# A split-precision recurrent kernel: the triangular inverse's closing steps and the products that use it move to other places in the engines' queues

**Profile.** The page is one execution under the profiler, slowest core; times in us unless marked ns, Lnnn a source line. Parts: engine busy times, 40 slices in busy tenths (PEclk is TensorE's granted clock), DMA queues, the critical chain, the costliest instruction groups (busy, mean ns, idle before and its releaser), DMA issues.

```text
span 1208.9 us, 21458 instructions
## 1 busy us (share of the span) xinstructions
PE 1180.8 (98%) x7016; PEld 1024.2 (85%) x7016; DVE 900.8 (75%) x1859; ACT 681.0 (56%) x1466; POOL 578.1 (48%) x629
## 2 busy tenths in 40 slices
PE   6899999999999999999999999999999999999998
PEld 5788888888888888888888888888888888888886
DVE  8867877778877678777678777787777787777864
ACT  6655555554556555556555565555565555655553
POOL 2644445535444545455454545354554445553534
PEclk9999999999999999999999999999999999999999
DMA  5111110111101111101111001111011111011000
GB/s 194 36 44 54 44 53 18 46 49 51 44 21 49 43 52 43 52 17 52 43 52 43 34 35 43 52 43 52 17 52 43 52 43 45 25 43 52 26 36 35
DMA packets 29795, 55.37 MB, mean 46 GB/s; under 512 B 2384, under 2 KB 3024, under 8 KB 29776
## 3 DMA queue, kind: packets, MB, share of 16 engines
q1 hardware_dynamic: 28800, 54.53, 12.4%
q10 hardware_dynamic: 976, 0.60, 0.2%
HBM read 38.35 MB, written 16.78 MB: 46 GB/s over the span
## 4 chain that ended last, share of the span: by engine, by line
PE 84%; ACT 10%; issue 3%; DVE 2%; POOL 0%; POOLq 0%; ACTq 0%; DVEq 0%
PE f_ps L1222 53%; PE y_ps L1222 8%; PE s_ps L1460 6%; PE a_ps L1222 4%; PE x_ps L1399 4%; ACT mix L528 3%; ACT xnT_hi L528 2%; PE f_ps L1256 2%; PE b_ps L1429 2%; PE a_ps L1394 1%; ACT actT_hi L661 1%; ACT s_hi L528 1%; ACT turn L528 1%; PE b_ps L1366 1%; PE a_ps L1366 1%
## 5 line engine op out<-in xcount | busy, mean ns | idle before, releaser
L1005 DVE TENSOR_TENSOR ypick<-x_ps,pick 128x256 f32<-128x256 f32 x192 | 81.2, 423 | 229.5 <-PE x_ps L1399 225.7
L528 ACT ACTIVATE turn<-a_ps 128x256 f32<-128x256 f32 x192 | 72.4, 377 | 189.7 <-PE a_ps L1394 189.7
L419 POOL TENSOR_TENSOR v_lo<-v,v_hi 128x512 fp32r<-128x512 f32 x64 | 82.5, 1288 | 202.1 <-ACT v_hi L528 202.1
L434 POOL TENSOR_TENSOR actT_lo<-act,actT_hi 128x512 fp32r<-128x512 f32 x64 | 91.7, 1434 | 162.1 <-ACT actT_hi L661 160.9
L1222 PE MATMUL f_ps<-xkT_hi,wfk_lo 128*128 128x256 f32 x512 | 151.5, 296 | 0.0
L1222 PE MATMUL f_ps<-xkT_lo,wfk_hi 128*128 128x256 f32 x512 | 144.6, 282 | 0.0
L1222 PE MATMUL f_ps<-xkT_hi,wfk_hi 128*128 128x256 f32 x512 | 144.4, 282 | 0.0
L440 POOL TENSOR_TENSOR o<-o,g 128x512 f32<-128x512 f32 x62 | 85.7, 1383 | 98.3 <-DVE o L1056 98.3
L916 DVE SCALAR_TENSOR_TENSOR mix<-xt,rest_mu,mix 128x256 f32<-128x256 f32 x128 | 117.7, 960 | 0.7 <-ACT mix L528 0.7
L1222 PE MATMUL f_ps<-wr_hi,xrT_lo 128*128 128x512 f32 x256 | 112.6, 440 | 0.0
L1222 PE MATMUL f_ps<-wv_hi,xnT_lo 128*128 128x512 f32 x256 | 108.0, 422 | 1.0
(11 more groups left out here) (206 smaller groups left out, 3464.7 us busy)
## 6 DMA issues: line engine op xcount, KB each, us to landing
x_in<-x SPq DMA_DIRECT2D x32, 512.0 KB, 3.3
x_res<-x SPq DMA_DIRECT2D x32, 512.0 KB, 4.2
out<-o SPq DMA_DIRECT2D x64, 256.0 KB, 2.0
stage<-Wv_t SPq DMA_DIRECT2D x2, 512.0 KB, 7.6
g<-Wfk_t SPq DMA_DIRECT2D x2, 512.0 KB, 10.8
x_res<-Wfv_t SPq DMA_DIRECT2D x2, 512.0 KB, 13.9
gate_r<-Wr_t SPq DMA_DIRECT2D x1, 512.0 KB, 11.8
o<-Wr_t SPq DMA_DIRECT2D x1, 512.0 KB, 12.7
```

The source lines that it names most:

```text
L419: nc.gpsimd.tensor_tensor(v[t.par][1][:, j], v32, v[t.par][0][:, j].bitcast(F32), ALU.subtract).then_inc(v_lo, 1)
L434: nc.gpsimd.tensor_tensor(actT[1][:, half], act32[:, half], actT[0][:, half].bitcast(F32), ALU.subtract).then_inc(act_lo, 1)
L528: return nc.scalar.activation(out_, in_, ACT.Copy, **kw)
L1005: V.tensor_tensor(ypick, x_ps[:, 0:C].unsqueeze(1).to_broadcast([P, 2, C]), pick[:, i - 1], ALU.mult).then_inc(picked, 1)
```

**Timings so far.**

- time, median of 3 runs: 1209.21 us (1208.23 to 1211.0)
- profiled execution: 1210.76 us, span 1208.9 us
- TensorE matmul (PE) busy: 1180.8 us, 98%
- VectorE (DVE) busy: 900.8 us, 75%
- ScalarE (ACT) busy: 681.0 us, 56%
- GpSimd (POOL) busy: 578.1 us, 48%
- TensorE's clock, mean over the span: 0.997 of full speed
- chain that ended last: PE 84%, ACT 10%, issue 3%, DVE 2%

**Reference program.**

```python
def step(W, qkv):
    q_t, k_t, v_t = qkv
    y_t = einsum('bds,bs->bd', W, q_t)
    err = einsum('bds,bs->bd', W, k_t) - v_t
    return W - 0.01 * err[:, :, None] * k_t[:, None, :], y_t

xn = layernorm(x)
h  = layernorm(xn) * gamma + beta          # keys, values, queries: h @ Wk.T + bk, ...
s  = xn + y                                # y: the scan over the rows
xr, xk = (mu * xn + (1 - mu) * previous_row(xn) for mu in (mu_r, mu_k))
g  = silu(sigmoid(xr @ W_r.T) * (square(relu(xk @ W_k.T)) @ W_v.T))
out = x + s * g
```

**Change tried.** On TensorE the last `double_blocks` of the tile before moves behind `kq_by_rows`, `inverse_transposed` moves in front of `kq_transposes` and takes another quarter of the bank `b_ps` (two waits fall away), and `outputs_and_keys`, `through_keys`, `s_and_y` and the doubling steps of the tile move to other places. ScalarE's and VectorE's queues are reordered with them. No operation is added or removed. `first_step` is not changed, `last_step` is changed in the same way as `step` (its part of the diff is left out here).

```diff
@@ -626,7 +626,7 @@
                     act.wait_ge(bg_mm, p.nth(1, 0))
                 copy(inv[0][:, 1], ypick[:, 1], scale=-LR)
                 act.wait_ge(yT_mm, p.nth(1, 1))
-                copy(inv[0][:, 0], b_ps[:, 0:C], scale=-LR).then_inc(t_hi, 1)
+                copy(inv[0][:, 0], b_ps[:, 3 * C:4 * C], scale=-LR).then_inc(t_hi, 1)
 
             def bg_high(p):
                 act.wait_ge(bg_mm, p.nth(1, 1))
@@ -677,28 +677,28 @@
                 p, n = t + -1, t + 1
                 if main:
                     kq_copy(t)
-                if prev:
-                    t_high(p)
-                if main:
                     kqT_copy(t, 0)
                     kqT_copy(t, 1)
                 if prev:
+                    t_high(p)
+                if main:
+                    v_high(t, 0)
+                if prev:
                     bg_high(p)
                 if main:
-                    v_high(t, 0)
                     at_high(t)
-                if prev:
-                    qg_high(p)
-                if main:
                     v_high(t, 1)
                     turned_blocks(t, 1)
+                if prev:
+                    qg_high(p)
                 if nxt:
                     transposed(n, 0)
-                if prev:
-                    s_high(p, 0)
                 if main:
                     relu(t, 0)
                     turned_blocks(t, 2)
+                if prev:
+                    s_high(p, 0)
+                if main:
                     squared(t, 0)
                 if nxt:
                     transposed(n, 1)
@@ -712,8 +712,8 @@
                 if nxt:
                     xn_high(n)
                 if main:
+                    turned_blocks(t, 4)
                     squared(t, 1)
-                    turned_blocks(t, 4)
                 if nxt:
                     key_high(n, 0)
                 if main:
@@ -1013,7 +1013,7 @@
 
             def t_low(p):
                 dve.wait_ge(t_hi, p.nth(1, 1))
-                for j, whole in ((1, ypick[:, 1]), (0, b_ps[:, 0:C])):
+                for j, whole in ((1, ypick[:, 1]), (0, b_ps[:, 3 * C:4 * C])):
                     last = V.scalar_tensor_tensor(inv[1][:, j], whole, -LR, inv[0][:, j].bitcast(F32),
                                                   ALU.mult, ALU.subtract)
                 last.then_inc(t_lo, 1)
@@ -1068,34 +1068,32 @@
                 p, n = t + -1, t + 1
                 if nxt and not begun:
                     stats(n)
+                if main and not begun:
+                    kq_rows(t)
                 if prev:
                     inverse_done(p)
                 if main and not begun:
-                    kq_rows(t)
-                if prev:
+                    v_rows(t, 0)
+                if nxt:
+                    carry_over(n)
+                if prev:
+                    xn_rebuilt(p, 0)
                     t_low(p)
-                if main and not begun:
-                    v_rows(t, 0)
-                if nxt:
-                    carry_over(n)
-                if prev:
-                    xn_rebuilt(p, 0)
                 if nxt and not begun:
                     normalise(n)
-                if prev:
-                    bg_low(p)
                 if main and not begun:
                     masked(t)
+                if prev:
+                    bg_low(p)
+                if main:
+                    pick_factors(t, 1)
+                if main and not begun:
                     v_rows(t, 1)
-                if main:
-                    pick_factors(t, 1)
                 if begun:
                     stats(n)
                     gate_mix(t, 0)
                     gate_mix(t, 1)
                     pick_factors(t, 2)
-                if prev:
-                    qg_low(p)
                 if main:
                     gate_low(t, 0)
                     gate_low(t, 1)
@@ -1106,6 +1104,8 @@
                 if main and not begun:
                     pick_factors(t, 2)
                 if prev:
+                    qg_low(p)
+                if prev:
                     s_low(p, 0)
                     y_added(p, 0)
                 if main:
@@ -1129,10 +1129,10 @@
                     pick_factors(t, 6)
                 if nxt:
                     key_low(n, 0)
+                if main:
+                    gated_mix(t, 0)
+                if nxt:
                     key_low(n, 1)
-                if main:
-                    gated_mix(t, 0)
-                if nxt:
                     gate_mix(n, 0)
                     gate_mix(n, 1)
                 if main:
@@ -1356,8 +1356,6 @@
                 if j == 0:
                     pe.wait_ge(kn_lo, t.nth(1, 1))
                     pe.wait_ge(qn_lo, t.nth(1, 1))
-                    if not (isinstance(t.pair, int) and t.off < 1):
-                        pe.wait_ge(t_lo, t.nth(1, 0))
                 dst = (b_ps, a_ps)[j]
                 rows = ak[t.par][:, j].bitcast(F32)
                 sources = [rows[:, 4 * DS:6 * DS], rows[:, 6 * DS:8 * DS]]
@@ -1401,9 +1399,7 @@
 
             def inverse_transposed(p):
                 pe.wait_ge(t_done, p.nth(1, 1))
-                if not (isinstance(p.pair, int) and p.off < 1):
-                    pe.wait_ge(qg_lo, p.nth(1, 0))
-                nc.tensor.transpose(b_ps[:, 0:C], ypick[:, 0], ident).then_inc(yT_mm, 1)
+                nc.tensor.transpose(b_ps[:, 3 * C:4 * C], ypick[:, 0], ident).then_inc(yT_mm, 1)
 
             def outputs_and_keys(p):
 
@@ -1533,59 +1529,58 @@
                 p, n = t + -1, t + 1
                 if main:
                     kq(t)
-                if prev:
-                    double_blocks(p, LEVELS)
-                if main:
                     v_half(t, 0, 0)
                     kq_by_rows(t)
                 if prev:
-                    inverse_transposed(p)
+                    double_blocks(p, LEVELS)
                 if main:
                     v_half(t, 0, 1)
                     v_half(t, 1, 0)
+                if prev:
+                    inverse_transposed(p)
+                if main:
                     kq_transposes(t, 0)
                     kq_transposes(t, 1)
-                if prev:
-                    outputs_and_keys(p)
-                if main:
                     v_half(t, 1, 1)
                     products(t)
+                if prev:
+                    outputs_and_keys(p)
+                if main:
                     k_half(t, 0, 0)
-                if prev:
-                    through_keys(p)
-                if main:
                     first_blocks(t)
                     k_half(t, 0, 1)
                     couple_blocks(t, 1)
                 if nxt:
                     xn_transposes(n, 0)
                 if prev:
-                    s_and_y(p, 0)
+                    through_keys(p)
                 if main:
                     double_blocks(t, 1)
                     k_half(t, 1, 0)
                     couple_blocks(t, 2)
                 if nxt:
                     xn_transposes(n, 1)
-                if main:
+                if prev:
+                    s_and_y(p, 0)
+                if main:
+                    double_blocks(t, 2)
                     k_half(t, 1, 1)
-                    double_blocks(t, 2)
+                    couple_blocks(t, 3)
                 if prev:
                     s_and_y(p, 1)
                 if main:
-                    couple_blocks(t, 3)
+                    double_blocks(t, 3)
                     r_half(t, 0, 0)
-                    double_blocks(t, 3)
+                    couple_blocks(t, 4)
                     r_half(t, 0, 1)
-                    couple_blocks(t, 4)
+                    double_blocks(t, 4)
                     r_half(t, 1, 0)
-                    double_blocks(t, 4)
+                    couple_blocks(t, 5)
                     r_half(t, 1, 1)
-                    couple_blocks(t, 5)
+                    double_blocks(t, 5)
                     kv_half(t, 0, 0)
-                    double_blocks(t, 5)
+                    couple_blocks(t, 6)
                     kv_half(t, 0, 1)
-                    couple_blocks(t, 6)
                     kv_half(t, 1, 0)
                     kv_half(t, 1, 1)
```

More of the change, by code:

```diff
@@ L679, in step @@
                     kq_copy(t)
+                    kqT_copy(t, 0)
+                    kqT_copy(t, 1)
                 if prev:
@@ L682, in step @@
                 if main:
-                    kqT_copy(t, 0)
-                    kqT_copy(t, 1)
+                    v_high(t, 0)
                 if prev:
@@ L687, in step @@
                 if main:
-                    v_high(t, 0)
                     at_high(t)
+                    v_high(t, 1)
+                    turned_blocks(t, 1)
                 if prev:
                     qg_high(p)
-                if main:
-                    v_high(t, 1)
-                    turned_blocks(t, 1)
                 if nxt:
```

(46 more changed lines are left out.)

**Effect.** Change in run time: +4.7%.

The changed kernel takes 1266.88 us (median of 4 runs, 1264.89 to 1268.5) against 1209.81 us of the kernel before: a ratio of 1.0472, with a 95% interval of [1.0451, 1.0493]. That is 57.1 us more, or 1.90 us in each of the 30 steps that the change reorders in full.

What follows compares the result with a forecast made beforehand. TensorE, busy 98% of the span, was taken to bound the kernel, so only queue order counts. About 1.8 us added less 0.7 removed, some 1 us a tile, 30 times, gave 30 us: 1237 us, range 1208 to 1262.

Steps and rivals of the forecast that it cites:

- The stall before the second key product: TensorE, second key product: waits while ScalarE makes two copies one after the other, hidden only by a doubling; 1.2 to 1.5 us a tile.
- What the change adds in all: Added waits of TensorE, before the second key product and the next tile's transpositions: about 1.8 us a tile.
- the second value rows: VectorE: they move behind the first pick (0.75 us), and the next tile's transpositions wait for them; 0.2 to 0.6 us.
- What the change gives back: Waits of TensorE removed at the gate rows, the last sum and the transposition: together 0.5 to 0.75 us a tile.
- moving ScalarE's copy for the fourth block step ahead of the squaring: Gate rows: TensorE no longer waits for a ScalarE copy standing after other work; some 0.4 us a tile.
- the closing sum and the transposition: TensorE: the sum no longer stands alone between large products, the transposition no longer waits for it; 0.1 to 0.35 us a tile.
- The strongest way to the other side: Copies hidden, or stall replacing a later VectorE wait: only removed waits count, about 1195 us; chance of over 0.2% faster 0.13.

**Why the prediction was right in the direction and wrong in the size.**

**The main cause.** The change puts two waits into TensorE's queue in each of 30 steps. TensorE waits for ScalarE before the second key product, which costs 1.20 us, and for VectorE's masks before the first block step, which costs 0.94 us, out of 2.60 us lost a tile. With only the order of two copies on ScalarE swapped the kernel took 1228.5 us; with only VectorE's normalising ahead of the inverse's low parts 1228.2 us; with both 1193.0 us, against 1266.9 us changed and 1209.8 us before. So 73.9 us hang on these two orders, more than the 57.1 us by which the change made the kernel slower.

**The stall before the second key product: right.** The prediction said that two copies of ScalarE, one after the other, would stand between the products through the keys and the next key product, and cost 1.2 to 1.5 us a tile. Measured 1.20 us in the trace and 1.28 us by the run that swapped the copies. One reading behind it was loose: of the 5 us that hid the two copies in the kernel before, only the copy of the products through the keys had all. The copy of the transposed rows began at 625.19 us and ended at 625.79, 1.6 us ahead of the key product at 627.43.

**What the change adds in all: wrong, by a term that was missing.** The prediction summed up about 1.8 us added a tile; the trace has 2.60. The step that failed is that it put the wait for VectorE's masks, before the first block step, at nothing without a reason. For VectorE it named only the second value rows, which moved behind the first pick (0.2 to 0.6 us forecast; 0.28 us in the trace). It did not go through VectorE's queue ahead of the masks. The low parts of the inverse stood ahead of normalising in the kernel before too, but ScalarE had made the high parts early, 4.3 us into the tile, and VectorE did not wait. Now the low parts stand just in front of normalising and wait 1.21 us for ScalarE, which ends the high parts only 7.9 us into the tile, after the copies of the transposed keys. Normalising thus starts late, meets GpSimd's low part of the values, and takes 1.97 us instead of 1.00. The masks start 1.6 us after their products have left TensorE's queue, and TensorE loses 0.94 us. The run with only the low parts moved behind normalising gave back 1.29 us a tile: the 0.94 us, about 0.1 us by which the product behind the wait followed late, and about 0.2 us of the 0.28 that hung on the same lateness. So the term of the second value rows came out within its range by luck: by their own place they cost 0.07 us.

Two moves make the high parts late: the transposition of the inverse on TensorE (6.0 us into the tile instead of 3.6) and their place on ScalarE behind the key copies. The transposition issued at 604.50 us, and ScalarE, idle until 605.13, came to the high parts at 605.89; so an estimate from these rows is that ScalarE's order accounts for about 1 us of the lateness. No run separates the two.

**Where the contention comes in.** With GpSimd held back until normalising was over, the kernel took 1257.3 us. Normalising took 1.00 us again, but the sum of two SBUF tiles behind it took 1.04 us instead of 0.28. Of the 0.97 us won at one place 0.32 us reached the end. So the loss does not hang on that one slow operation: VectorE's chain ran late and met GpSimd one operation further on.

**What the change gives back: right in size, wrong in its reason.** The prediction said 0.5 to 0.75 us a tile; the trace has about 0.74 us. It said that moving ScalarE's copy for the fourth block step ahead of the squaring removes 0.40 us of that. That step is wrong: this move alone, in the kernel before, did take the wait away, but put two waits for VectorE's gate products in its place and made the kernel slower (1219.4 us), and putting the copy back in the kernel without stalls changed nothing (1193.7 against 1193.0 us). The 0.40 us come from the new places of the block steps, not from this copy: in the run with the copy put back it ended 0.57 us before TensorE needed it. The other 0.42 us are the joint between keys and queries and the values, where the closing sum is gone and VectorE's gate product is in time; less 0.08 us for the transposition this is the 0.34 us for which the prediction named 0.1 to 0.35 and only the closing sum and the transposition as reasons. So the size of the whole came out right in part by luck. That VectorE's gate product changed places with one of the two low parts of the next tile's keys beside it is in the diff, and the traces speak for it as the reason that it is in time; no run separates it from the rest.

**The sum and the range.** 1.90 us a tile instead of 1.0, and 1266.9 us instead of 1237, above a range that ended at 1262. The prediction's own terms, 1.8 less 0.7, give 1.1 us a tile and 1242 us; the rounding down is 5 us of the 30 missed. The strongest way to the other side, that the stall only takes the place of a later wait, did not happen: without the stall before the second key product the kernel was 38.4 us faster, without the other 38.7, without both 73.9, which is the sum of the two to within 5%. The 1195 us named for it were reached only when both were taken out by hand (1193.0 us).

**What to carry to other kernels.**

When steps of a chain move in the queue of the engine that bounds the kernel, walk every other engine's queue from the moved step to the next thing the bounding engine waits for, with a start and an end for each entry; one queue walked and one walked only in part is how over a third of the loss was missed here. Two waits on different engines in one step of a loop can add in full, and the cure was not a faster operation but the order of two neighbours in a queue. A wait that a move takes away pays only if nothing behind it waits in its place: one copy moved alone made the kernel before 10 us slower, and the same copy's place made no difference in the new order.

**What the runs showed of the hardware.**

An operation of VectorE that reads two tiles in SBUF, or scales one in SBUF, can be held by an operation of GpSimd that runs beside it, and then ends just after GpSimd's: normalising took 1.97 us instead of 1.00 (it ended at 608.79 us, GpSimd's operation at 608.50), the sum of two SBUF tiles 1.04 instead of 0.28 (605.69 and 605.54), the mix of the next tile 3.66 behind two operations of GpSimd instead of 0.87 with none (610.80 and 610.52). The masks' first operation, which reads PSUM and one SBUF tile, took 0.42 us with GpSimd running beside it and 0.41 us without. The Trainium skill, page "SBUF — State Buffer", section "Who interferes with whom", states that VectorE and GpSimd share one pair of ports as an exclusive lock, held for a whole instruction and taken by VectorE's two-port modes or for a second SBUF input. The ends of these operations agree with it, and so does GpSimd's own part beside normalising, which took 1.53 us instead of 1.30, as if held in turn.

A wait that the list of waits shows as 0.95 us cost 1.20 us in the queue, and two waits of 0.28 and 0.18 us are not named in it. The ends of matmuls are modelled. The distance between start times is the better measure.
